# Expert results added into three DRAM tables in turn instead of two

## What was changed

The number of tables (`CHAINS`) goes from 2 to 3. Tile t is added into table t % 3, and its add waits for that of tile t - 3. Each stage has one more table of 1152 x 256 floats, filled with zeros during layer a (18 fills of slots and tables instead of 16), loaded at the stage's end and added to `x`: the first two tables before the one-hot sums, the third after them. The rings `xg` (8) and `e_y` (4) stay as they are.

```diff
-XG, YS, CHAINS, W_GROUPS = 8, 4, 2, 4
+XG, YS, CHAINS, W_GROUPS = 8, 4, 3, 4
...
             f_dve(dve, 1, 0)
-            for c in range(CHUNKS):
-                f_last_dve(dve, 1, 0, 0, c)
+            for i in range(CHAINS - 1):
+                for c in range(CHUNKS):
+                    f_last_dve(dve, 1, 0, i, c)
             f_ended_dve(dve, 1, 0, 0)
-            f_last_dve(dve, 1, 0, 1, 0)
+            f_last_dve(dve, 1, 0, CHAINS - 1, 0)
             norm_dve(dve, 2, 0)
             f_ended_dve(dve, 1, 0, 1)
-            f_last_dve(dve, 1, 0, 1, 1)
+            f_last_dve(dve, 1, 0, CHAINS - 1, 1)
...
             f_dve(dve, 3, 1)
-            for c in range(CHUNKS):
-                f_last_dve(dve, 3, 1, 0, c)
+            for i in range(CHAINS - 1):
+                for c in range(CHUNKS):
+                    f_last_dve(dve, 3, 1, i, c)
             for c in range(CHUNKS):
                 f_ended_dve(dve, 3, 1, c)
             for c in range(CHUNKS):
-                f_last_dve(dve, 3, 1, 1, c)
+                f_last_dve(dve, 3, 1, CHAINS - 1, c)
```

## The program it belongs to

```python
x = x + _L0_attn_a_ref(_layernorm(x), ...)
x = x + _L0_ffn_ref(_layernorm(x), ...)
x = x + _L0_attn_b_ref(_layernorm(x), ...)
x = x + _L0_ffn_ref(_layernorm(x), ...)

def _L0_ffn_ref(x, ...):
    shared = _silu_and_mul(x @ shared_gate_up_w.T) @ shared_down_w.T
    shared = shared * sigmoid(x @ sgate_w.T)
    routing_weights = softmax(x @ gate_w.T)
    topk_w, topk_ids = top_k(routing_weights, 4)
    for e in range(16):
        coef = sum(where(topk_ids == e, topk_w, 0.0))
        acc = acc + (_silu_and_mul(x @ w13[e].T) @ w2[e].T) * coef[:, None]
    return shared + acc
```

## Where the time went without the edit

| | before |
|---|---|
| median of three runs | 1231.82 us |
| the profiled execution: its time | 1234.12 us |
| the profiled execution: its span | 1232.2 us |
| TensorE busy | 1166.7 us (95%) |
| VectorE busy | 806.1 us (65%) |
| ScalarE busy | 752.8 us (61%) |
| GpSimd busy | 600.5 us (49%) |
| adds into the tables (`sums_d`), 88 | 137.4 us of GpSimd, 1562 ns each |
| GpSimd idle before them | 115.1 us, most of it for ScalarE `e_y` (70.1 us) |
| DMA from issue to landing, adds into the tables and their fills and loads | 3.6 / 3.9 / 9.0 us (min / median / max) |
| the same, table loads to SBUF alone | 3.8 / 4.7 / 6.9 us |
| chain that ended last, by engine | PE 78%, DVE 6%, DMA 5%, POOL 5% |

### Profiler output for the unedited kernel

One profiled execution on the slowest core, in us unless ns is written; L12 is line 12 of the kernel. 1 busy time (PEld: TensorE's weight loads), 2 busy tenths in 40 slices (PEclk: granted clock), 3 DMA queues, 4 the chain that ended last, 5 costly groups with the idle time before them and its releaser, 6 DMA issues.

```text
span 1232.2 us, 23050 instructions
## 1 busy us (share of the span) xinstructions
PE 1166.7 (95%) x7484; PEld 1005.6 (82%) x7484; DVE 806.1 (65%) x2038; ACT 752.8 (61%) x1734; POOL 600.5 (49%) x497
## 2 busy tenths in 40 slices
PE   6999999999899799988999999999999998978997
PEld 5888888888778567768999999999999987856775
DVE  7867777776785333477777777777777778632345
ACT  5866667666543233427888888878887875323332
POOL 3211222112127356624776767777767742745663
PEclk9999999999999899999999999999999998989999
DMA  3366666662255777741312222222222113567666
GB/s 116 87 173 179 182 163 172 184 171 69 65 156 186 212 132 140 129 104 48 95 63 74 60 60 60 65 62 62 72 77 61 34 48 119 199 193 149 114 114 147
DMA packets 95207, 141.59 MB, mean 115 GB/s; under 512 B 8346, under 2 KB 74138, under 8 KB 94746
## 3 DMA queue, kind: packets, MB, share of 16 engines
q1 hardware_dynamic: 74400, 102.32, 29.8%
q0 software_dynamic: 15744, 20.98, 9.8%
q10 hardware_dynamic: 4986, 17.30, 4.7%
HBM read 99.71 MB, written 40.86 MB: 114 GB/s over the span
## 4 chain that ended last, share of the span: by engine, by line
PE 78%; DVE 6%; DMA 5%; POOL 5%; issue 3%; ACT 2%; SPq 0%; DVEq 0%; ACTq 0%
PE ps L276 18%; PE ps L278 18%; PE ps L277 18%; PE ps L1116 8%; PE ps L1141 6%; POOL slots_d L1291 5%; PE ps L551 2%; PE ps L1093 2%; PE ps L1129 2%; DMA rows_a<-a_rows_d 1%; DMA sums_d<-e_y,xg 1%; DVE valT L762 1%; DMA xg<-slots_d 1%; PE ps L1686 1%; PE ps L565 1%
## 5 line engine op out<-in xcount | busy, mean ns | idle before, releaser
L1297 POOL DMA_INDIRECT sums_d<-e_y,xg x88 | 137.4, 1562 | 115.1 <-ACT e_y L1222 70.1
L1418 DVE COPY e_hT<-ps 88x256 f32<-88x256 f32 x94 | 39.5, 420 | 160.2 <-PE ps L1129 160.2
L1116 PE MATMUL ps<-w,e_xT 128*128 (+1 forms) x376 | 131.5, 473 | 0.8 <-ACT e_xT L1205 0.6
L427 POOL TENSOR_TENSOR aw_lo<-aw_raw,aw_hi 128x512 fp32r<-128x512 f32 x32 | 42.3, 1326 | 151.5 <-ACT aw_hi L423 151.5
L276 PE MATMUL ps<-xn_hi,aw_hi 128*128 128x512 f32 x256 | 111.1, 434 | 1.9 <-DVE bmat_lo L790 1.9
L857 DVE TENSOR_TENSOR m_a<-ps,e_a 128x384 f32<-128x384 f32 x128 | 71.2, 556 | 58.5 <-PE ps L551 57.8
L278 PE MATMUL ps<-xn_hi,aw_lo 128*128 128x512 f32 x256 | 101.5, 396 | 0.0
L277 PE MATMUL ps<-xn_lo,aw_hi 128*128 128x512 f32 x256 | 100.9, 394 | 0.0
L1141 PE MATMUL ps<-w,e_hT 88*128 (+1 forms) x376 | 99.9, 389 | 0.0
L656 ACT COPY late<-ps 128x256 f32<-128x256 f32 x128 | 47.8, 373 | 70.4 <-PE ps L278 70.3
L427 POOL TENSOR_TENSOR ms_b_lo<-m_b,ms_b_hi 128x384 fp32r<-128x384 f32 x64 | 65.1, 1019 | 49.3 <-ACT ms_b_hi L423 49.3
(11 more groups left out here) (311 smaller groups left out, 4129.9 us busy)
## 6 DMA issues: line engine op xcount, KB each, us to landing
rows_a<-a_rows_d SPq DMA_DIRECT2D x64, 256.0 KB, 5.1
xg<-slots_d SPq DMA_DIRECT2D x94, 144.0 KB, 2.5
slots_d<-slot_init SPq DMA_DIRECT2D x10, 1152.0 KB, 6.7
w<-moe_up ACTq DMA_DIRECT2D x12, 704.0 KB
wconv_raw<-b_conv SPq DMA_DIRECT2D x16, 513.0 KB, 3.5
aw_raw<-a_heads SPq DMA_DIRECT2D x32, 256.0 KB, 2.9
wvo_raw<-b_vo SPq DMA_DIRECT2D x16, 512.0 KB, 3.2
rows_b<-b_rows_d SPq DMA_DIRECT2D x32, 256.0 KB, 4.7
```

The lines of the kernel that those rows point to most:

```text
L427: return nc.gpsimd.tensor_tensor(dst[1], src, f32(dst[0]), ALU.subtract).then_inc(sem(done_sem), 1)
L1116: ins = nc.tensor.matmul(ps[:, 2 + t % 2, 0:2 * E_HIDDEN], e_xT[:, t % 2, k], weights_of(w13, t, at_w, k * 2 * E_HIDDEN, 2 * E_HIDDEN), st ...
L1297: nc.gpsimd.indirect_dma_start(sums_d[f][t % CHAINS], bass.IndirectOffsetOnAxis(ap=xg[:, t % XG, ROW_ID:ROW_ID + 1].bitcast(U32), axis=0), ...
L1418: nc.vector.tensor_copy(e_hT[0:HALF_E, t % 2], ps[0:HALF_E, 4 + t % 2, 0:2 * P].rearrange("p (j m) -> p j m", j=2)).then_inc(sem("e_hT"), 1)
```

## Timing with the edit

Change in run time: +0.42%.

The kernel with three tables takes 1237.56 us (median of 20 runs, 1233.41 to 1245.97), the kernel before, run beside it, 1232.26 us (20 runs). The ratio is 1.0042, with a 95% interval of 1.0029 to 1.0054: 5.2 us slower. The profiled execution has a span of 1237.4 us, that of before 1232.2 us.

The account below looks back on a forecast made before the run. The prediction took TensorE, at one tile per 2.49 us, to bound the steady stretch, and the added VectorE additions to lie on the path: 1231.8 + 5.2 + 0.3 - 1.0 = 1236.3 us, 8 times in 10 between 1231 and 1241 us.

Parts of the forecast that it names:

- The additions cost 5.2 us, all on the path: End of each expert stage: four VectorE additions more to add the third table to x, 2.6 us each stage, 5.2 in all.
- the third table's loads did land in time: End of each expert stage: the extra table loads should land before VectorE comes to them; no size of its own.
- The steady stretch gains nothing: Steady stretch of both expert stages: waits run through TensorE at one tile per 2.49 us, so a third table gains nothing.
- The stall at a stage's start stays: Start of each expert stage: tile 9's load still waits for tile 1's add, 8.43 us to land plus 5.26 us load.
- The add of tile 3 went out early: Start of an expert stage: tile 3's add waits for tile 0 instead and goes out about 4 us earlier.
- A gain of 1.0 us from less crowding: Both expert stages: adds and loads crowd each other a little less, 0.5 us gained per stage, 1 us together.
- 0.3 us for the larger fills: First attention stage: two more fills of about 1 MB, put at 0.3 us of cost.
- The strongest way to the other side: Start of each expert stage: tile 1's landing and tile 9's load come earlier, stall shrinks 4 us each, 1229 us.

## Afterwards

### Why the prediction was right

Forecast were 1236.3 us within 1231 to 1241 us, 0.4% slower, as a sum of 5.2 us for more additions, 0.3 us for more fills and 1.0 us gained from less crowded DMAs. Measured were 1237.56 us, 0.42% slower than the kernel before (1232.26 us). The mechanism was right in its main terms; the small gain was not there, and without it the forecast's sum would have been 1237.3 us. The main cause is that the third table's sums have to be added to `x` by four more VectorE additions at the end of each expert stage, where the next norm, or the end of the kernel, waits for them: eight additions took 5.26 and 5.27 us in place of 2.61 us for four. Two tables with four additions more per stage, and nothing else changed, ran at 1.0044 (1.0027 to 1.0062) of the kernel before, like the change with its 1.0042; three tables with those four additions left out ran at 0.9989 (0.9975 to 1.0004).

- **The additions cost 5.2 us, all on the path.** Right. The traces show 2 x 2.65 us, the run that had the additions alone +5.4 us (3.3 to 7.7). They stand behind the last tile's work on VectorE and ahead of the next norm, or of the end of the kernel. VectorE is not idle among them, so the third table's loads did land in time, as forecast.
- **The steady stretch gains nothing.** Right. One tile per 2.49 us before and after, set by TensorE, though GpSimd's waits for the last add into the same table fell from 38.0 to 7.7 us. GpSimd is busy 1.56 us with an add and has 0.9 us to spare per tile; a wait there costs nothing.
- **The stall at a stage's start stays, since tile 9's load into the ring of eight `xg` buffers still waits for tile 1's add, which reads the token numbers in the same buffer.** Right. In the second stage the add took 8.43 us to land before and 8.30 us after, the load behind it 5.26 and 5.44 us; in the first 8.02 and 8.15, 4.83 and 5.65 us. TensorE's own idle time in this is smaller: 3.41 and 4.25 us in the two stages before, 4.37 and 4.31 us after. The add of tile 3 went out early, as forecast. The decisive run released the `xg` buffers early, by copying the token numbers out of them, and kept three tables: TensorE did not wait for any load after a stage's first tile, and the kernel ran at 0.9929 (0.9902 to 0.9957) of the one before.
- **A gain of 1.0 us from less crowding.** Not borne out. TensorE's waits for loads after a stage's first tile came to 7.7 us in both stages together before and 8.7 us after; in the two other runs that kept the ring's wait to 7.1 us with two tables and 8.2 us with three. Stage by stage the tiles took 132.1 and 131.7 us before, 133.9 and 131.3 us after, and in those two runs 134.6 and 129.8 us with two tables (541.20 - 406.56 and 1224.01 - 1094.26), 132.0 and 130.3 us with three. The mean is 132.0 us with two tables and 131.9 us with three; a difference of 1 us would not show above this spread. The run without the third table's additions allows anything from 3.1 us gained to 0.5 us lost.
- **0.3 us for the larger fills.** Too small to see; the profiled execution came to the end of the first stage's scatters 1.1 us earlier than before (405.02, before 406.11), with two more fills behind it, and 0.8 us later in the run without the third table's additions (406.91).
- **The strongest way to the other side, that the stall shrinks by 4 us in each stage, to 1229 us,** did not come, for the reason given: the stalled load hangs on the landing of one add whose own start the third table doesn't move.

What the prediction did not see is what stood behind the wait of the ring. It gave the third table no use of its own. In these runs it has none as long as the wait for the `xg` buffers is there, and it has one when that wait is gone. Releasing the buffers early with two tables changed nothing (1.0005, 0.9987 to 1.0023), since the two tables' adds then fell behind the tiles and ended late, with 3.56 and 3.73 us of waiting for the tables at the stages' ends, and the first stage's tiles took 3.7 us more than with three tables (129.3 against 125.6; the second's 125.5 both). With three tables the same release gave 8.2 us more, net of 5.3 us for the additions. Each of the two waits hid what removing the other was worth. A longer ring for the results (`e_y`) in place of the third table was not tried.

That an add must wait for the last one into its table at all is not in question in any run here; the Trainium skill says in "DMA: Bandwidth & Descriptors", "Rules for kernel authors", that an accumulating DMA reads its destination and writes it later, so that another write in between is lost, and that one must wait for the earlier DMA's semaphore. No run here tried it without. The same page of the Trainium skill, in "Anatomy of one DMA — SWDGE (gpsimd) path", gives a fixed cost of about 2.0 us per DMA. For an add of 128 KB its fit gives an estimate of 2.3 us, not counting the issue. In the trace of the kernel before the adds took a median of 3.8 and 3.9 us from issue to landing in the two steady stretches, 1.56 us of it on GpSimd, so the trace agrees; it does not hold for the stages' starts, where one took over 8 us.

### What to carry to other kernels

Where one completed transfer releases two things, a ring's buffer and the next member of a chain, follow both before removing one: the wait that ends last is the only one with a price, and the next one behind it takes over as soon as it goes. Copies of an accumulator cost a merge at the end; here all of it lay on the path, 2.65 us per table and stage. Before adding a copy, look whether the chain that ended last goes from add to add (there the copy paid here, 8.2 us) or through something else (then that comes first, and the copy after it). And a chain's length is not what an engine loses by it: 13.7 us of DMA stood in the chain where TensorE was idle for 4.3, and the stage's tiles got 6.2 us shorter when that wait was gone.

### What the runs showed of the hardware that was not expected

- The second add of a stage takes nearly twice as long to land as one in the steady stretch, or more: 8.02 and 8.43 us before, 8.15 and 8.30 us after, 7.97 and 7.75 us with two tables and the early release, 7.03 and 6.85 us in the run without the third table's additions, against medians of 3.8 to 4.2 us in the steady stretches. In that time the DMA engines move the next experts' weights too, and before the change the core's traffic is 200 GB/s between 405 and 443 us, against 124 to 138 GB/s between 460 and 520 us. That the weights slow it is argued from this and was not tried.
- TensorE's idle time at a stage's start is followed by a stretch at a lower granted clock: after waits of 1.74 and 2.57 us in the second stage with three tables the granted clock was 0.56 of full between 1118.7 and 1122 us, most of it at the lower of the two levels (1.2 of 2.4 GHz), and a tile's four matmuls took 2.31 us there, against 1.19 us later. With three tables and the early release these waits are gone, and the clock was 1.00 from 1099 to 1125 us.
- Once the adds have fallen behind the tiles, they stay behind for the rest of the stage: with two tables and early release the last add of the second stage went out at 1212.59 us, 4.7 us after the copy of its tile into `e_y` began (1207.85 us).
